# Gate logits of a routed FFN: plain float32 matmuls from ht with three gate columns instead of matmuls on rounded parts with six

**Trace summary.** The page is one execution under the profiler, slowest core; times in us unless marked ns, Lnnn a source line. Parts: engine busy times, 40 slices in busy tenths (PEclk is TensorE's granted clock), DMA queues, the critical chain, the costliest instruction groups (busy, mean ns, idle before and its releaser), DMA issues.

```text
span 1719.3 us, 27356 instructions
## 1 busy us (share of the span) xinstructions
PE 1637.6 (95%) x8320; PEld 1450.9 (84%) x8320; DVE 1246.9 (73%) x1689; ACT 952.5 (55%) x1359; POOL 184.2 (11%) x129
## 2 busy tenths in 40 slices
PE   6886868999999999999999999999999999999998
PEld 4664666988989989989889889899899898898887
DVE  6895748967668668668677676686686686776886
ACT  3432443755646647557557556466475575564664
POOL 5553532000000000000000000000000000000000
PEclk9998979999999999999999999999999999999999
DMA  6757597756656657557567566566576575675875
GB/s 199 246 206 267 192 349 239 215 176 201 205 182 208 196 183 219 177 188 232 166 193 224 167 203 202 186 207 195 183 220 175 187 233 166 192 218 171 259 236 168
DMA packets 115074, 353.82 MB, mean 206 GB/s; under 512 B 14716, under 2 KB 14940, under 8 KB 114780
## 3 DMA queue, kind: packets, MB, share of 16 engines
q1 hardware_dynamic: 113996, 352.48, 65.8%
q10 hardware_dynamic: 1040, 0.88, 0.2%
HBM read 298.68 MB, written 71.40 MB: 215 GB/s over the span
## 4 chain that ended last, share of the span: by engine, by line
PE 84%; DVE 6%; DMA 3%; SPq 3%; ACT 2%; issue 2%; POOL 0%; DVEq 0%; ACTq 0%
PE bank L997 42%; PE bank L985 40%; DVE hg_lo L568 3%; DMA w_raw<-in_w_dram 2%; PE bank L914 2%; DMA x_raw<-in_xs_dram 1%; ACT x_hi L429 1%; PE bank L898 1%; SPq L217 1%; ACT hg_hi L437 1%; DVE ht L562 1%; SPq L186 0%; DVE w_lo L795 0%; SPq L194 0%; SPq L279 0%
## 5 line engine op out<-in xcount | busy, mean ns | idle before, releaser
L455 ACT ACTIVATE w_hi<-w_raw 128x1024 fp32r<-128x1024 f32 x368 | 390.3, 1062 | 427.3 <-PE bank L997 364.9
L795 DVE TENSOR_TENSOR w_lo<-w_raw,w_hi 128x1024 fp32r<-128x1024 f32 x360 | 439.2, 1221 | 205.9 <-ACT w_hi L455 205.3
L985 PE MATMUL bank<-h_hi,w_hi 128*128 128x384 f32 (+1 forms) x1472 | 486.5, 331 | 16.9 <-ACT ge L492 14.7
L985 PE MATMUL bank<-h_lo,w_hi 128*128 128x384 f32 (+1 forms) x1472 | 485.5, 330 | 0.0
L985 PE MATMUL bank<-h_hi,w_lo 128*128 128x384 f32 (+1 forms) x1472 | 485.4, 330 | 0.0
L997 PE MATMUL bank<-w_hi,act_hi 128*128 128x512 f32 x1056 | 418.4, 396 | 1.0 <-DVE w_lo L795 1.0
L997 PE MATMUL bank<-w_hi,act_lo 128*128 128x512 f32 x1056 | 417.6, 395 | 0.0
L997 PE MATMUL bank<-w_lo,act_hi 128*128 128x512 f32 x1056 | 417.6, 395 | 0.0
L985 PEld LDWEIGHTS bank<-h_hi,w_hi 128*128 128x128 f32 x1472 | 279.8, 190 | 19.5 <-issue 16.0
L985 PEld LDWEIGHTS bank<-h_lo,w_hi 128*128 128x128 f32 x1472 | 280.0, 190 | 1.0
L985 PEld LDWEIGHTS bank<-h_hi,w_lo 128*128 128x128 f32 x1472 | 279.9, 190 | 0.0
(11 more groups left out here) (172 smaller groups left out, 1204.3 us busy)
## 6 DMA issues: line engine op xcount, KB each, us to landing
w_raw<-in_w_dram SPq DMA_DIRECT2D x368, 512.0 KB, 4.1
h_raw<-h_park SPq DMA_DIRECT2D x132, 256.0 KB, 3.1
out_dram<-acc SPq DMA_DIRECT2D x128, 256.0 KB, 2.9
acc<-out_dram SPq DMA_DIRECT2D x126, 256.0 KB, 3.8
x_raw<-in_xs_dram SPq DMA_DIRECT2D x32, 516.0 KB, 7.0
h_park<-ht SPq DMA_DIRECT2D x16, 1024.0 KB, 4.9
b_all<-in_b_dram SPq DMA_DIRECT2D x3, 512.0 KB, 5.4
h_park<-zeros SPq DMA_DIRECT2D x6, 256.0 KB, 11.8
```

Source lines behind the costliest of these rows:

```text
L455: act.activation(w_hi[:, r, :], w_raw[:, r, :], ACT.Copy).then_inc(w_hi_done, 1)
L795: dve.tensor_tensor(w_lo[:, r, :], w_raw[:, r, :], w_hi[:, r, :].bitcast(f32), ALU.subtract).then_inc(w_lo_done, 1)
L985: last = pe.matmul(bank[L1_BANK + u % 2][:, 0:size(g) * C], a[:, w, k * P:(k + 1) * P], b[:, 0:size(g), k * C:(k + 1) * C], start=(k + i = ...
```

**Starting point.**

- time before, median of three: 1719.84 us (1719.51 to 1721.92)
- the profiled execution's own time: 1720.8 us
- span of the profile: 1719.3 us
- TensorE busy (whole span): 1637.6 us, 95%
- VectorE busy: 1246.9 us, 73%
- ScalarE busy: 952.5 us, 55%
- GpSimd busy: 184.2 us, 11%
- chain that ended last, by engine: PE 84%, DVE 6%, DMA 3%, SPq 3%, ACT 2%

**Task.**

```python
# x (64, 64, 1024); h = conv(x) + ctx[:, :, None] + bias
vision_strength = mean(abs(h[:, :19, :])); text_strength = mean(abs(h[:, 19:, :]))
router_input = concatenate([h, text_strength / (vision_strength + 1e-8)], axis=-1)
gate_logits = router_input @ gate_w + gate_b              # (64, 64, 3), contraction over 1024 + 1
gate_scores = softmax(gate_logits); top_val, top_idx = top_k(gate_scores, 2)
top_val = top_val / (sum(top_val) + 1e-8)
for i in range(2):
    j = top_idx[:, 0, i]                                   # one expert per sample, by its first row
    moe_out += top_val[..., i:i+1] * (act_j(h @ w1[j] + b1[j]) @ w2[j] + b2[j])
return x + moe_out
```

**Patch.** The rounded copies `hg_hi` and `hg_lo`, the split gate weight `gate_w` and the instructions that make them are gone. Each quad's logits are eight float32 matmuls (one for each 128 of the contraction) of the three raw gate columns with `ht` itself, instead of sixteen with six columns on the rounded parts; they wait for the transposes of their quad instead of for the split. The logits have three rows instead of six, and the router adds no pair of rows any more.

```diff
--- before.py
+++ after.py
@@ -76,7 +76,7 @@
 
     with ctx:
         h_park = nc.dram_tensor("h_park", (ROWS, P, KC * C), f32, kind="Internal").ap()
-        logits_park = nc.dram_tensor("logits_park", (2 * E, B * C), f32, kind="Internal").ap()
+        logits_park = nc.dram_tensor("logits_park", (E, B * C), f32, kind="Internal").ap()
         bank = [ctx.enter_context(nc.psum_tensor(f"bank{i}", [P, 512], f32)) for i in range(8)]
 
 
@@ -89,9 +89,8 @@
 
         traits = sb("traits", [P, E, 4 + 3 * KC])
         b1_t = sb("b1_t", [P, E * KC])
-        logits = sb("logits", [B, 2 * E, C])
-        logit_out = sb("logit_out", [2 * E, 2, 4 * C])
-        gate_w = sb("gate_w", [P, 2, KC, 2 * E], f32r)
+        logits = sb("logits", [B, E, C])
+        logit_out = sb("logit_out", [E, 2, 4 * C])
         gate_raw = sb("gate_raw", [P, KC, E])
         stat = sb("stat", [P, B, 2])
         fold = sb("fold", [P, C])
@@ -128,8 +127,6 @@
             x_hi = cb("x_hi", [P, 2, 4 * XW], f32r)
             x_lo = cb("x_lo", [P, 2, 4 * XW], f32r)
             ht = cb("ht", [P, 2, 4 * KC, C])
-            hg_hi = cb("hg_hi", [P, 4 * KC, C], f32r)
-            hg_lo = cb("hg_lo", [P, 4 * KC, C], f32r)
             t_hi = cb("t_hi", [P, 2 * CONV_GROUPS, P], f32r)
             t_lo = cb("t_lo", [P, 2 * CONV_GROUPS, P], f32r)
             shift = cb("shift", [P, CONV_GROUPS, P], f32r)
@@ -148,12 +145,12 @@
             sem("s_taps"), sem("s_cond"), sem("s_bias"), sem("s_gate"), sem("s_b1"), sem("s_b2"), sem("s_gl"), sem("s_logits"))
         pool_step, dve_step, spare_rows, last_out = sem("pool_step"), sem("dve_step"), sem("spare_rows"), sem("last_out")
         consts, zeros_done, pick_done = sem("consts"), sem("zeros_done"), sem("pick_done")
-        t_hi_done, t_lo_done, ctx_mm, shift_done, gate_done = sem("t_hi_done"), sem("t_lo_done"), sem("ctx_mm"), sem("shift_done"), sem("gate_done")
+        t_hi_done, t_lo_done, ctx_mm, shift_done = sem("t_hi_done"), sem("t_lo_done"), sem("ctx_mm"), sem("shift_done")
 
         x_in = [sem(f"x_in{i}") for i in range(4)]
         x_copied = sem("x_copied")
         x_hi_done, x_lo_done, conv_mm, ht_done, stat_done = sem("x_hi_done"), sem("x_lo_done"), sem("conv_mm"), sem("ht_done"), sem("stat_done")
-        hg_hi_done, hg_lo_done, gate_mm, logits_done = sem("hg_hi_done"), sem("hg_lo_done"), sem("gate_mm"), sem("logits_done")
+        gate_mm, logits_done = sem("gate_mm"), sem("logits_done")
         h_out = [sem(f"h_out{i}") for i in range(2)]
         logits_out = [sem(f"logits_out{i}") for i in range(2)]
 
@@ -428,20 +425,12 @@
                     act.wait_ge(conv_mm, CONV_GROUPS * (q - 1))
                 act.activation(x_hi[:, q % 2, half], x_raw[:, q % 2, half], ACT.Copy).then_inc(x_hi_done, 1)
 
-            def split_ht(q, a):
-
-                half = slice(2 * KC * a, 2 * KC * (a + 1))
-                act.wait_ge(ht_done, CONV_GROUPS * (q + 1))
-                if q:
-                    act.wait_ge(gate_mm, q)
-                act.activation(hg_hi[:, half, :], ht[:, q % 2, half, :], ACT.Copy).then_inc(hg_hi_done, 1)
-
             def keep_logits(q):
 
                 act.wait_ge(gate_mm, q + 1)
                 if q >= 2:
                     act.wait_ge(logits_out[q % 2], 16 * (q // 2))
-                act.activation(logit_out[:, q % 2, :], bank[GATE_BANK + q % 2][0:2 * E, 0:4 * C], ACT.Copy).then_inc(logits_done, 1)
+                act.activation(logit_out[:, q % 2, :], bank[GATE_BANK + q % 2][0:E, 0:4 * C], ACT.Copy).then_inc(logits_done, 1)
 
             def split_h(g, s):
                 act.wait_ge(h_in[s], g * 16 + 16)
@@ -465,9 +454,6 @@
                 if q < QUADS - 1:
                     for a in range(2):
                         split_x(q + 1, a)
-                if q >= 1:
-                    for a in range(2):
-                        split_ht(q - 1, a)
                 if q in (QUADS - 2, QUADS - 1):
                     for s in range(3):
                         split_h(0, 3 * (q - QUADS + 2) + s)
@@ -546,26 +532,14 @@
             shift_flat = shift[:, :, :].rearrange("p g m -> p (g m)")
             link(dve.tensor_copy(shift_flat, shift_raw))
             dve.tensor_tensor(shift_flat[B:P], shift_raw[B:P], shift_flat[B:P].bitcast(f32), ALU.subtract).then_inc(shift_done, 1)
-            dve.wait_ge(s_gate, 16)
-            dve.memset(gate_w[:, 1, :, E:2 * E].bitcast(f32), 0.0)
-            dve.tensor_copy(gate_w[:, 1, :, 0:E], gate_raw[:, :, :])
-            link(dve.tensor_copy(gate_w[:, 0, :, 0:E], gate_raw[:, :, :]))
-            dve.tensor_tensor(gate_w[:, 0, :, E:2 * E], gate_raw[:, :, :], gate_w[:, 0, :, 0:E].bitcast(f32), ALU.subtract).then_inc(gate_done, 1)
-
             def turn(q, g):
 
                 dve.wait_ge(conv_mm, CONV_GROUPS * q + g + 1)
                 if g == 0 and q >= 2:
                     dve.wait_ge(h_out[q % 2], 16 * (q // 2))
-                    dve.wait_ge(hg_lo_done, 2 * (q - 1))
+                    dve.wait_ge(gate_mm, q - 1)
                     dve.wait_ge(stat_done, 2 * (q - 1))
                 dve.transpose(ht[:, q % 2, :, CG * g:CG * (g + 1)], bank[g][:, :]).then_inc(ht_done, 1)
-
-            def split_ht(q, a):
-
-                half = slice(2 * KC * a, 2 * KC * (a + 1))
-                dve.wait_ge(hg_hi_done, 2 * q + a + 1)
-                dve.tensor_tensor(hg_lo[:, half, :], ht[:, q % 2, half, :], hg_hi[:, half, :].bitcast(f32), ALU.subtract).then_inc(hg_lo_done, 1)
 
             def strength(q, a):
 
@@ -607,8 +581,7 @@
                 link(dve.tensor_scalar(ratio[b], sums[b, 1:2], 1.0 / ((C - VIS) * L), vis[b], ALU.mult, ALU.mult))
                 link(dve.scalar_tensor_tensor(out=add[b], in0=gate_last[b, :], scalar=ratio[b], in1=gate_bias[b, :], op0=ALU.mult, op1=ALU.add))
 
-                link(dve.tensor_tensor(score[b], logits[b, 0:E, 0], logits[b, E:2 * E, 0], ALU.add))
-                link(dve.tensor_tensor(score[b], score[b], add[b], ALU.add))
+                link(dve.tensor_tensor(score[b], logits[b, :, 0], add[b], ALU.add))
                 link(dve.reduce_max(best[b], score[b], AX.X))
                 link(dve.tensor_scalar(score[b], score[b], best[b], -87.3, ALU.subtract, ALU.max))
 
@@ -718,8 +691,7 @@
 
                 dve.tensor_tensor(second, sel, first, ALU.subtract)
                 for e in range(E):
-                    last = dve.scalar_tensor_tensor(out=lge[e], in0=logits[:, e, :], scalar=add[:, e:e + 1], in1=logits[:, E + e, :],
-                                                    op0=ALU.add, op1=ALU.add)
+                    last = dve.tensor_scalar(lge[e], logits[:, e, :], add[:, e:e + 1], None, ALU.add)
                 link(last)
                 link(dve.tensor_tensor(top, lge[0], lge[1], ALU.max))
                 link(dve.tensor_tensor(top, top, lge[2], ALU.max))
@@ -769,11 +741,9 @@
                     early_pairs()
                 if q == EARLY_Q + 4:
                     early_table()
-                for a in range(2):
-                    if q < QUADS:
+                if q < QUADS:
+                    for a in range(2):
                         turn(q, a)
-                    if q >= 1:
-                        split_ht(q - 1, a)
                 for a in range(2):
                     if q < QUADS:
                         turn(q, 2 + a)
@@ -904,16 +874,15 @@
 
             def gates(q):
 
-                pe.wait_ge(hg_lo_done, 2 * q + 2)
+                pe.wait_ge(ht_done, CONV_GROUPS * (q + 1))
                 if q == 0:
-                    pe.wait_ge(gate_done, 1)
+                    pe.wait_ge(s_gate, 16)
                 if q >= 2:
                     pe.wait_ge(logits_done, q - 1)
                 for k in range(KC):
-                    for i, t in enumerate((hg_hi, hg_lo)):
-                        last = pe.matmul(bank[GATE_BANK + q % 2][0:2 * E, 0:4 * C], gate_w[:, i, k, :],
-                                         t[:, :, :].rearrange("p (b k) c -> p b k c", b=4)[:, :, k, :],
-                                         start=(k + i == 0), stop=(k == KC - 1 and i == 1))
+                    last = pe.matmul(bank[GATE_BANK + q % 2][0:E, 0:4 * C], gate_raw[:, k, :],
+                                     ht[:, q % 2].rearrange("p (b k) c -> p b k c", b=4)[:, :, k, :],
+                                     start=(k == 0), stop=(k == KC - 1))
                 last.then_inc(gate_mm, 1)
 
             def sums(to, n):
```

**Outcome.** The edit hardly moved the run time (-0.47%).

| | before | after |
|---|---|---|
| median of five executions | 1719.84 us (1717.31 to 1721.92) | 1712.46 us (1708.96 to 1713.34) |
| ratio, 95% interval | | 0.9953 (0.9938 to 0.9967) |
| span of the profile | 1719.3 us | 1711.0 us |
| TensorE busy | 1637.6 us | 1660.7 us |
| VectorE busy | 1246.9 us | 1182.3 us |

The change takes 7.4 us off the medians, 0.5%. TensorE is busy 23 us longer and the kernel is faster nevertheless.

A forecast was written before the change was run, and what follows sets the result against it. With the split out of the convolution loop, TensorE alone was to set the pace. Regular quads +2 us, late transfer -4.5 and start with early routing -4 sum to -6.5 us: 1713.5 us, range 1707 to 1722.

The forecast's parts named there:

- Regular quads: Convolution stage: a quad goes from 10.37 to 10.5 us, 0.15 us more, costing about 2 us over a dozen quads.
- Late input transfer: Convolution stage near 145 us: an older quad's gates run during the wait for the transfer, saving about 4.5 us.
- Start and early routing: Start of the convolution loop and early routing, which block the split similarly: together give back another 4 us.
- Everything later shifts with the end of the convolution.: After the convolution stage: all later work moves by the stage's whole change, -6.5 us.
- The slower outcome: Convolution stage: float32 costs 4.5 us a quad, gates meet irregular quads' low clock; +5 us, 1725 us, chance of slower 0.17.

**Why the prediction was right, and which terms were off.**

The forecast was 1713.5 us with 0.65 for faster; 1712.46 us was measured, 7.4 us less than before. The main cause is that the irregular quads of the convolution stage no longer hang on the split of `ht`, neither on its result nor on its work on VectorE and ScalarE. The lead of the new kernel (how much earlier it starts the same work) grows from 2.1 us at the gates of quad 6 to 12.3 at those of quad 11. The first expert group starts 11.2 us earlier (185.76 us in place of 196.92), and about 3 us of that are lost later.

- **Regular quads, forecast 0.15 us slower each, about 2 us in all.** The mechanism was right: TensorE alone sets the pace, as its timeline without a gap shows. The size was off: eight float32 matmuls take 3.54 us, not the estimated 3.9, against 1.87 us of old gates and 1.8 us of waiting, so a quad went from 10.37 to 10.28 us. (The sum also put the convolution at 6.6 us, though 6.7 had been read; 6.74 was measured.) Over the regular quads this is a gain of about half a microsecond. A float32 matmul of 256 columns takes 443 ns (3.54 us for eight), a rounded one took 117 (1.87 us for sixteen), so float32 takes 3.8 times as long. The Trainium skill ("FP8 and Floating Point Precision", section TensorE Precision Notes) says that true float32 makes four passes through the array; the measured 3.8 is close to that. The price of float32 is real: in a kernel that still makes the split and lets the float32 gates wait for it, the quad took 11.95 us and the kernel 1738.85 us.

- **Late input transfer, forecast 4.5 us.** In the old kernel an input transfer that went out at 135.08 us held ScalarE, ScalarE the split, and the split the gates of an older quad. The forecast let these gates run during the wait. The lead grew by 7.0 us there, from 5.3 us at the gates of quad 9 to 12.3 at those of quad 11. With the first group's loads moved behind the last input transfer in both kernels, so that no transfer is late, the lead at quad 13 was 5.7 us in place of 12.5, which shows that this is where most of the gain was. What the forecast left out is that the transfer itself moves: it took its departure as given. SyncE sends it 9.06 us after the first of the first group's loads, and these wait for the early routing, whose last instruction VectorE ended at 125.0 us in the old kernel and at 115.3 in the new. So the transfer left at 127.44 us, 7.6 us sooner, and only 4.7 of the 12.3 us of lead were made behind it. In a kernel that still makes the split, but in which no gate reads it or waits for it, the routing ended at 122.0 us, the transfer left 2.6 us sooner than in the old kernel, and 5.5 us were made behind it. So the gates' missing wait gives about what was forecast, and the rest needs the split's work to be gone.

- **Start and early routing, forecast 4 us together.** They gave 1.8 us (quad 0, where the gates no longer wait 1.6 us) and 3.2 us (between quads 6 and 9), 5.0 together. With the unread split kept, the second is 1.6 us. The other half needs the split's work to be gone: the small routing instructions stand in VectorE's queue among the subtractions, and VectorE was busy for 18.5 of the 20 us from 100 to 120 us in the old kernel, 19.6 with the unread split and 11.2 in the new. Some of these instructions were also slow themselves: one that writes a single element of the table took 2.41 us in the old kernel, beside a GpSimd subtraction from 122.50 to 124.93 us, and 0.15 us in the new, where GpSimd stood idle. How much is queue and how much is GpSimd was not separated.

- **"Everything later shifts with the end of the convolution."** This step failed. From expert group 1 to group 20 the lead fell from 11.6 to 8.9 us, in unchanged code in which TensorE never waits. The second layer of a group took 33.73 us in place of 33.60. An unused tile that puts the later tiles back at their old addresses brings the 33.60 us back, and 2.6 us from group 1 to group 20; the kernel took 1708.19 us with it. So the smaller logits and the missing gate weight, 1152 bytes a partition less, moved the tiles behind them, and this cost 2.6 us.

The total came out about 1 us from the forecast by luck, because two errors cancelled in part: 11.2 us gained where 6.5 were forecast, and 2.6 us lost to an address shift that was not thought of. Which access of the second layer is slower at the new address was not tried. Between the gates of quad 13 and the first expert group 1.3 us of the lead goes, since the old kernel's gates of quad 14 did not wait (they began 8.37 us after those of quad 13, in the new kernel 10.28). A further 0.6 us went in the last three groups; the first group of four samples takes between 45.7 and 47.6 us in the various traces, and this is open.

The slower outcome that the forecast named (float32 at 4.5 us a quad, at the half clock in the irregular quads) did not come about: all gate records of the new kernel last 376 to 379 ns, and its gates follow the convolution without a pause. Where float32 gates still waited for the split, those of quad 10 came after 9.2 us of idle TensorE, ran at a granted clock of 0.50 at first and took 4.95 us. The lower clock level (1.2 of 2.4 GHz) met the convolution of the new kernel instead: after the wait for the late transfer, in which TensorE had nothing to do, six convolution matmuls took 2.90 us at a granted clock of 0.50, against 1.4 to 1.6 us in regular quads. Between 140 and 160 us the granted clock was 0.66 of full speed in the old kernel and is 0.83 in the new.

**What to carry to other kernels.**

When a slower instruction replaces a chain over three engines, compare its price with the wait that it removes: here 1.7 us more matmul stood against 1.8 us of waiting, so the regular pace hardly moved and the gain lay in the places where the chain met something late. In such places ask two things apart, what no longer waits and what no longer stands in an in-order queue; here each was worth about half, 5.4 and 5.7 us at the end of the convolution stage. Ask also what sends the late thing off: here it was routing work in the queue that the change made shorter, so the late transfer itself moved by 7.6 us. After a change of tile sizes, compare the period of untouched loops, since a shift of addresses can take back part of a small gain, and an unused tile tells it apart.

**What the runs showed of the hardware.**

The effect of the address shift was not expected: with all tiles behind the logits and the gate weight 1152 bytes lower in each partition, 144 second-layer matmuls took 33.73 us in place of 33.60, about 1 ns each, while the first-layer matmuls of the same loop stayed at 33.30 us. Of the operands in SBUF, the on-chip memory, only the second layer's `act_hi` and `act_lo` lie behind that point; its weights, and both operands of the first layer, lie ahead of it. Tiles of the other engines moved as well, so that `act_hi` and `act_lo` are the cause is not shown. The group's time was the same in every trace with the same addresses (66.90 us a group in three kernels, 67.04 in four), so it belongs to the layout and not to the execution.
